# Repeated field rows loaded for two units at a time

### What is the reference?

```
e = stack(tbl_f[ids[:, f]] for f in 0..31)            # 2048 x 32 x 16
xk = x0 = e
for W in (W0, W1, W2):                                # each 32 x h x 64
    xk = relu(einsum('bmd,bhd,mhk->bkd', x0, xk, W))
    outs.append(sum(xk, axis=2))
z = concatenate(outs + [dense_ctx])
y = relu(relu(z @ W_top1 + b_top1) @ W_top2 + b_top2) @ W_top3
```

### What was edited?

One call of `keep_rows` fills two neighbouring slots of the ring. Its two transfers carry 16 KB for each partition (1 MB each) and are issued for every second unit. The call waits for the second layer's product of the second of the two units that its slots held, one unit later than before for the first slot. Each pair of slots has one semaphore, and `products(1, ...)` waits on that of its pair. The bytes and the ring of ten slots stay.

```diff
@@ -139,7 +139,7 @@
         s_took = sem("wide_taken")
         s_l0 = sem("l0_tile_done")
         s_stored = sem("fields_stored")
-        s_kept = [sem(f"rows_kept{i}") for i in range(KEPT)]
+        s_kept = [sem(f"rows_kept{i}") for i in range(KEPT // 2)]
         s_prod = {1: sem("prod1_ready"), 2: sem("prod2_ready")}
         s_unit = sem("unit_done")
         s_x = {1: sem("x1_ready"), 2: sem("x2_ready")}
@@ -183,15 +183,17 @@
                 sp.dma_start(x0_rows[p].rearrange("j m n -> m j n"), fields[:, :, :]).then_inc(s_stored, 16)
 
             def keep_rows(n):
+
                 s, g = n // 4, n % 4
                 if n >= KEPT:
-                    sp.wait_ge(s_prod[2], n - KEPT + 1)
+                    sp.wait_ge(s_prod[2], n - KEPT + 2)
+                a = n % KEPT
                 for r in range(2):
                     row = 16 * r + GT * g
                     sp.dma_start(
-                        kept[64 * r:64 * r + 64, n % KEPT, :, :].rearrange("p a n -> p (a n)"),
-                        x0_rows[s // 2, s % 2:s % 2 + 1, row:row + GT, :].rearrange("j m n -> j (m n)")
-                        .to_broadcast([64, GT * BLK])).then_inc(s_kept[n % KEPT], 16)
+                        kept[64 * r:64 * r + 64, a:a + 2, :, :].rearrange("p u a n -> p (u a n)"),
+                        x0_rows[s // 2, s % 2:s % 2 + 1, row:row + 2 * GT, :].rearrange("j m n -> j (m n)")
+                        .to_broadcast([64, 2 * GT * BLK])).then_inc(s_kept[a // 2], 16)
 
             store_fields(0)
             for n in range(UNITS):
@@ -199,7 +201,8 @@
                     store_fields(n // 8 + 1)
                 if n % 8 == 0:
                     sp.wait_ge(s_stored, 16 * (n // 8 + 1))
-                keep_rows(n)
+                if n % 2 == 0:
+                    keep_rows(n)
             for g, (first, tiles) in enumerate(GROUPS):
                 sp.wait_ge(s_taken, 7 * (g + 1))
                 c = slice(first * NB, (first + tiles) * NB)
@@ -399,7 +402,7 @@
                 if q % 4 == 0:
                     dve.wait_ge(s_x[layer], q // 4 + 1)
                 if layer == 1:
-                    dve.wait_ge(s_kept[q % KEPT], 32 * (q // KEPT + 1))
+                    dve.wait_ge(s_kept[q % KEPT // 2], 32 * (q // KEPT + 1))
                 if n >= BUFS:
                     dve.wait_ge(s_unit, n - BUFS + 1)
                 nc.vector.tensor_tensor(prod[:, BUFS * (layer - 1) + n % BUFS, :, :], kept[:, q % KEPT, :, :],
```

### What does the profiler show before the change?

One profiled execution on the slowest core, in us unless ns is written; L12 is line 12 of the kernel. 1 busy time (PEld: TensorE's weight loads), 2 busy tenths in 40 slices (PEclk: granted clock), 3 DMA queues, 4 the chain that ended last, 5 costly groups with the idle time before them and its releaser, 6 DMA issues.

```text
span 1505.0 us, 14456 instructions
## 1 busy us (share of the span) xinstructions
PE 1351.1 (90%) x5496; PEld 454.3 (30%) x5496; DVE 1159.7 (77%) x534; ACT 502.0 (33%) x732; POOL 644.4 (43%) x677
## 2 busy tenths in 40 slices
PE   2043999999999999999999999999999999999997
PEld 2021332332333233332333333333333333333333
DVE  0002788988898988888988988888999888888881
ACT  0021333343333334333433333333334343333221
POOL 6745045444455544354444555453545442111110
PEclk8556999999999999999999999999999999999998
DMA  6027999999999999999999999999999999889820
GB/s 157 7 44 152 199 215 212 214 219 214 208 215 218 209 211 199 206 203 205 213 216 214 213 215 204 207 202 203 214 214 219 219 217 210 198 199 202 195 57 0
DMA packets 71075, 283.49 MB, mean 188 GB/s; under 512 B 26887, under 2 KB 35722, under 8 KB 38110
## 3 DMA queue, kind: packets, MB, share of 16 engines
q1 hardware_dynamic: 53438, 275.46, 84.9%
q0 software_dynamic: 16384, 4.23, 2.6%
q10 hardware_dynamic: 1184, 2.88, 0.5%
HBM read 278.30 MB, written 4.20 MB: 188 GB/s over the span
## 4 chain that ended last, share of the span: by engine, by line
PE 63%; DVE 20%; issue 8%; another core or an unknown queue 5%; ACT 3%; DMA 1%; POOL 0%; SPq 0%; DVEq 0%; ACTq 0%; POOLq 0%
PE accs L460 45%; DVE prod L405 20%; PE acc L449 7%; PE wide L439 4%; PE exch L481 2%; PE exch L475 1%; PE wide L431 1%; PE exch L500 1%; PE exch L476 1%; ACT sq L304 1%; DMA prod<-in_sel_sums 1%; DVE parts L394 1%; PE exch L487 1%; ACT xp L324 0%
## 5 line engine op out<-in xcount | busy, mean ns | idle before, releaser
L405 DVE TENSOR_TENSOR prod<-kept,xp 128x2048 f32<-128x2048 f32 x512 | 1142.2, 2283 | 224.7 <-PE accs L460 121.4
L460 PE MATMUL accs<-prod,w2s 128*64 128x512 f32 x2048 | 978.5, 601 | 34.5 <-DVE prod L405 28.5
L460 PE MATMUL accs<-prod,w1s 128*64 128x512 f32 x2048 | 966.6, 601 | 16.6 <-issue 16.6
L217 POOL DMA_INDIRECT emb<-in_tbl,idx x512 | 484.0, 945 | 167.8 <-issue 144.7
L460 PEld LDWEIGHTS accs<-prod,w1s 128*64 128x64 f32 x2048 | 257.2, 137 | 416.4 <-issue 413.4
L460 PEld LDWEIGHTS accs<-prod,w2s 128*64 128x64 f32 x2048 | 251.0, 136 | 232.2 <-issue 136.8
L304 ACT ACTIVATE sq<-wide 128x1024 f32<-128x1024 f32 x160 | 163.3, 1020 | 329.7 <-PE wide L439 240.8
L246 POOL TENSOR_TENSOR x3y<-x3y 64x512 f32<-64x512 f32 x32 | 40.7, 1272 | 481.6 <-ACT x3y L333 481.6
L449 PE MATMUL acc<-sq,u 128*64 128x512 f32 x640 | 197.4, 599 | 0.2 <-ACT sq L304 0.2
L226 POOL TENSOR_TENSOR zin<-zin 128x512 f32<-128x512 f32 x32 | 40.9, 1280 | 188.9 <-ACT zin L327 183.6
L439 PE MATMUL wide<-x,sums 64*128 64x512 f32 x320 | 81.2, 503 | 14.8 <-ACT x L293 9.2
(11 more groups left out here) (38 smaller groups left out, 370.5 us busy)
## 6 DMA issues: line engine op xcount, KB each, us to landing
kept<-x_rows SPq DMA_DIRECT2D x512, 512.0 KB
emb<-in_tbl,idx POOLq DMA_INDIRECT x512
x_rows<-fields SPq DMA_DIRECT2D x32, 128.0 KB
prod<-in_sel_fold ACTq DMA_DIRECT2D x1, 2560.0 KB
w1s<-in_L_rec_W SPq DMA_DIRECT2D x2, 256.0 KB
w2s<-in_L_rec_W SPq DMA_DIRECT2D x2, 256.0 KB
wt<-in_W_top SPq DMA_DIRECT2D x1, 512.0 KB
prod<-in_sel_sums SPq DMA_DIRECT2D x1, 320.0 KB
```

Source lines behind the costliest of these rows:

```text
L217: pool.indirect_dma_start(emb[t % 2][:, m, :], None, tables[m], bass.IndirectOffsetOnAxis(ap=idx[:, t, m:m + 1].bitcast(U32), axis=0)).the ...
L405: nc.vector.tensor_tensor(prod[:, BUFS * (layer - 1) + n % BUFS, :, :], kept[:, q % KEPT, :, :], xp[layer][:, :].unsqueeze(1).to_broadcast ...
L460: return mm(accs[64 * (layer - 1):64 * layer, s % 2, :], wk[layer][:, t, :], prod[:, BUFS * (layer - 1) + n % BUFS, i, :], start=t == 0, s ...
```

### What were the times without the change?

| what | value |
|---|---|
| time, median of three runs | 1502.88 us |
| the profiled execution's own time | 1507.02 us |
| its span | 1505.0 us |
| TensorE (PE) busy | 1351.1 us, 90% |
| VectorE (DVE) busy | 1159.7 us, 77% |
| queue q1, which carries the row loads: share of the 16 DMA engines' span | 84.9% |
| bytes moved | 283.49 MB, mean 188 GB/s |
| chain that ended last | PE 63%, DVE 20%, issue 8%, another core or an unknown queue 5% |

### What happened to the run time?

The kernel now needs 7.5% more time.

The change made the kernel slower. It took 1612.67 us (median of ten runs, 1608.25 to 1623.37) against 1500.63 us for the kernel before in the same session: 112 us more, a ratio of 1.0753 (95% interval 1.0726 to 1.0779).

A forecast was written before the change was run, and what follows sets the result against it. TensorE was taken to bound the steady stretch, DMA engines close behind. With the load on the path, 64 rounds of 21.2 us in place of 20.2 cost 64 us, counted as 50, giving 1553 us, range 1490 to 1620 us.

The forecast's parts named there:

- the sum for the loop: Loop of two steps of products, then the load they release: 9.1 + 12.1 = 21.2 us for four units.
- The deduction of 14 us: VectorE's lead over TensorE was to hide some of the 64 us lost over 64 rounds, so 50 us was counted.
- A base: Steady pace of the kernel before: about 40 products in 100 us are 20 units, so four units take some 20.2 us.
- That TensorE bounds the kernel before: In the steady stretch TensorE is busy 95 to 99 of every 100 us; DMA share is 0.91 to 1.02.
- That the lead shrinks from three steps to two: A pair's load goes out after step n - 3, needed at step n: 9.1 us of lead for twice the bytes.
- The load's duration: A pair's 2.1 MB at 210 to 223 GB/s takes 9.4 to 10.0 us, plus 2.4 us landing: 11.8 to 12.4 us.
- The way to the other side: 16 KB packets move bytes faster, the load fits two steps, ending near 1480 us; chance 0.12 for faster by over 1%.

### Why the prediction had the direction and too little of the size

The main cause is a load that must land whole within too short a lead. After the change, VectorE cannot start on either unit of a pair before all 2.1 MB have landed. That is 12.29 us (median in the chain) after the issue. Between the product that releases the pair's slots and the first that needs the pair lie two steps of two products each, 9.1 us. The load and the products then form a loop of 22.32 us for four units (a turn; there are 64), where the kernel before, bound mostly by TensorE, took 20.60 us. In a session in which the kernel before took 1504.98 us, the same late issue, but with the pair cut into four transfers and each unit waiting only for its own two, gave 1500.78 us; those four transfers with one semaphore for the pair gave 1597.22 us, against 1612.67 us for the change. So what costs the time is the wait for the whole pair, neither the late release nor the packet size by itself. Of the 7.5% that the change lost, at most 1.4, by which the ratios of the last two differ (1.0611 and 1.0753), are left to the larger transfers.

The forecast had this mechanism and 50 us of loss where 112 us were measured. Two of its steps failed, both in the size of the loss. The larger is the sum for the loop, 21.2 us for four units where 22.32 us were measured, or 72 us over 64 turns. The other is the deduction of 14 us for a lead of VectorE over TensorE, of which nothing was seen. A base that was too low, 20.2 us for 20.60 us, worked the other way by 26 us, which was luck. 72 + 14 - 26 us make the 60 us by which the forecast time of 1553 us fell short.

Point by point:

- That TensorE bounds the kernel before, with the DMA engines close behind, held. TensorE is 63% of its chain.
- That the lead shrinks from three steps to two while the bytes double, and that the load so comes onto the path, held. The row loads are 30% of the chain after, and VectorE waited for them for 229.9 us. With the second layer five units behind the first in place of six, which gives a third step of lead and leaves the transfers as they are, these waits fell to 25.6 us, and the kernel took 1520.89 us.
- The load's duration was forecast at 11.8 to 12.4 us, from 9.4 to 10.0 us for the bytes and 2.4 us for the landing of a small transfer. It held, at 12.29 us. That these are its two parts is not shown: with the third step of lead the same two transfers took 14.67 to 16.04 us between 200 and 600 us. The Trainium skill, page "DMA: Bandwidth & Descriptors", section "Anatomy of one DMA", counts a DMA as about 2.0 us of fixed cost plus the bytes at 436 GB/s, a fit for transfers issued by GpSimd. The traces agree with the fixed part: the 16 KB transfer of the indices, issued by SyncE, landed after 2.0 to 2.4 us. They do not agree with the rate, as 193 GB/s at a DMA share of 0.91 are 212 GB/s at a full one, and the measurement decides.
- The sum for the loop failed: 21.2 us forecast, 22.32 us measured. It left out SyncE's issue of the first transfer, about 0.5 us in each turn (the chain shows 0.44 us and the gaps beside it). It also left out VectorE's split of the embeddings, 1.02 us once in 16 units, so 0.26 us a turn. The two are 0.76 of the 1.1 us, and a load of 12.29 us in place of 12.1 is 0.19 us more. The rest, below 0.2 us, is not accounted for.
- The deduction from 64 to 50 us, because VectorE's lead over TensorE would hide some, was the step that failed in reasoning. The loop runs from a product to a load to the next product and does not pass TensorE, so work queued for TensorE cannot shorten it. TensorE's own waits for products grew from 28.5 to 100.6 us, and 64 turns of 22.32 - 20.60 us are 110 of the 112 us, so nothing was hidden.
- The base was 20.2 us for four units, from a count of VectorE's instructions as products. In the three stretches of 100 us that it came from, one instruction in each is a split of the embeddings; the 117 that are left give 20.5 us. The pace measured over 224 units was 20.60 us.
- The measured time lies inside the stated range of 1490 to 1620 us, but near its upper end.
- The way to the other side, faster bytes in 16 KB packets, did not happen. The queue of the row loads had its packets in hand for 84.9% of 1505.0 us before, 1278 us, and for 80.9% of 1603.9 us after, 1298 us, for the same 275 MB. The Trainium skill, page "DMA: Bandwidth & Descriptors", section "Rules for kernel authors", asks for 128 partitions and 1 MiB or more in a transfer for most bandwidth. The transfers here write 64 partitions each. The step from 512 KB to 1 MB in each, at a DMA share of 0.91 to 1.02 in stretches of 100 us, brought none; transfers to 128 partitions were not run.

### What carries over to other kernels?

Before merging transfers into a ring, count the lead in time: from the event that frees the last slot of the merged piece to the first use of any of it, against issue, transfer and landing of the whole piece. If the two do not fit, the loop of use and reload can set the pace, as it did here though TensorE had been busy for 90% of the span, and the work queued for TensorE hid nothing. Where fewer waits or issues are wanted, merge them only as far as the consumer can still start on the first part, or give the ring the lead back; in this kernel, pairs issued together with a semaphore for each unit kept the time of single loads.

### What did the runs show of the hardware?

- Half as many large packets of twice the size gave the DMA engines no time back. The packets of 8 KB or more fell from 32965 (71075 less 38110 smaller ones) to 16579 (50593 less 34014) for the same bytes, and the packet time of the queue that carries the row loads stayed within 2%, 1278 and 1298 us.
- A DMA share near full does not mean that nothing waits for a transfer. After the change it stood at 0.91 to 0.94 in three stretches of 100 us while VectorE lost 229.9 us to late rows over the span. Two loads of 12.29 us to a turn of 22.3 us overlap by some 2 us, so the engines are seldom idle, and still VectorE waited for rows 100 times.
- The same load took longer where it was given more lead. With two steps of lead the loads in the chain took 12.29 us in the median (13.63 us at most); with three steps, at a DMA share of 0.99 from 200 to 600 us (0.92 with two), the same 1 MB transfers stood in the chain with 14.67 to 16.04 us in that stretch. That more loads in flight share the engines would be a reason; it is argued, not shown.
- With the second layer five units behind the first, not six, the pairs ran 31 us faster than the loads of single units (1520.89 against 1551.62 us), the other way round than with six. This is unexplained.
